# Node order within a quad of tiles: every fourth node to a tile, in a graph layer on one core

**Trace summary.** The page is one execution under the profiler, slowest core; times in us unless marked ns, Lnnn a source line. Parts: engine busy times, 40 slices in busy tenths (PEclk is TensorE's granted clock), DMA queues, the critical chain, the costliest instruction groups (busy, mean ns, idle before and its releaser), DMA issues.

```text
span 2006.7 us, 48976 instructions
## 1 busy us (share of the span) xinstructions
PE 1815.2 (90%) x12255; PEld 1628.6 (81%) x12255; DVE 1527.9 (76%) x2425; ACT 679.4 (34%) x846; POOL 1463.0 (73%) x1552
## 2 busy tenths in 40 slices
PE   7899999998889899999898899888998998998997
PEld 6788888788788888888787788777887887887886
DVE  7588887777667788887777787777787777777775
ACT  4333333333333333333333333333333333333332
POOL 0677777777777777777777777777777777777774
PEclk9999999999989999999999999999999999999998
DMA  8766666666666667766666666666666666666663
GB/s 260 240 178 172 177 176 172 168 168 167 168 156 167 167 172 178 175 173 177 169 169 168 167 169 173 171 170 168 168 168 168 169 176 169 169 168 168 167 169 95
DMA packets 157555, 345.59 MB, mean 172 GB/s; under 512 B 39670, under 2 KB 82996, under 8 KB 157268
## 3 DMA queue, kind: packets, MB, share of 16 engines
q0 software_dynamic: 73200, 199.98, 38.4%
q1 hardware_dynamic: 77876, 139.15, 26.2%
q10 hardware_dynamic: 6192, 3.29, 0.7%
HBM read 326.26 MB, written 16.00 MB: 171 GB/s over the span
## 4 chain that ended last, share of the span: by engine, by line
PE 29%; POOL 27%; issue 13%; DMA 12%; DVE 10%; ACTq 4%; ACT 4%; SPq 1%; POOLq 0%; DVEq 0%
POOL gath L740 26%; PE zp L982 11%; DMA gath<-src_table,idx 10%; PE mp L1003 6%; PE sum_p L1015 5%; DVE zp L866 4%; PE mp L995 4%; ACTq L672 3%; ACT sig L793 3%; DVE acts L879 2%; DVE lhs L841 2%; PE mp L441 2%; PE zp L447 1%; ACTq L669 1%; DVE msgs L889 1%
## 5 line engine op out<-in xcount | busy, mean ns | idle before, releaser
L740 POOL DMA_INDIRECT gath<-src_table,idx x1525 | 1445.2, 948 | 516.5 <-issue 442.4
L982 PE MATMUL zp<-rhs,lhs 128*128 128x256 f32 x3126 | 748.1, 383 | 5.4 <-DMA rhs<-dst_table 5.4
L982 PEld LDWEIGHTS zp<-rhs,lhs 128*128 128x128 f32 x3126 | 571.5, 193 | 68.4 <-DMA rhs<-dst_table 5.5
L866 DVE TENSOR_TENSOR zp<-zp,gath 128x1024 f32<-128x1024 f32 (+1 forms) x391 | 470.8, 1204 | 176.3 <-DMA gath<-src_table,idx 120.3
L793 ACT ACTIVATE sig<-zp 128x1024 f32<-128x1024 f32 x391 | 400.5, 1024 | 482.2 <-issue 226.6
L785 ACT COPY aT<-mp 128x512 f32<-128x512 f32 x391 | 229.0, 586 | 754.4 <-PE mp L995 742.7
L1003 PEld LDWEIGHTS mp<-w_square,aT 128*128 128x128 f32 x3126 | 422.5, 196 | 10.7
L1003 PE MATMUL mp<-w_square,aT 128*128 128x128 f32 x3126 | 421.5, 279 | 0.0
L1015 PE MATMUL sum_p<-hot,msgs 128*128 128x64 f32 x3126 | 397.4, 271 | 0.6 <-DVE msgs L889 0.6
L995 PE MATMUL mp<-ident,acts 128*128 128x128 f32 x1563 | 248.3, 282 | 157.1 <-DVE acts L879 156.4
L1015 PEld LDWEIGHTS sum_p<-hot,msgs 128*128 128x128 f32 x3126 | 385.1, 194 | 0.8 <-DVE msgs L889 0.8
(11 more groups left out here) (88 smaller groups left out, 342.6 us busy)
## 6 DMA issues: line engine op xcount, KB each, us to landing
lhs<-in_dst_rows SPq DMA_DIRECT2D x196, 256.0 KB
lhs<-in_e_ch SPq DMA_DIRECT2D x196, 256.0 KB
direct<-src_table ACTq DMA_DIRECT2D x2432, 1.0 KB
direct<-src_table SPq DMA_DIRECT2D x2432, 1.0 KB
gath<-src_table,idx POOLq DMA_INDIRECT x1525
rhs<-dst_table SPq DMA_DIRECT2D x196, 64.0 KB
src_table<-gath SPq DMA_DIRECT2D x12, 512.0 KB, 3.9
dst_table<-sig SPq DMA_DIRECT2D x6, 512.0 KB, 5.5
```

The source lines that it names most:

```text
L740: return pool.indirect_dma_start(out=to, out_offset=None, in_=table[:, :], in_offset=bass.IndirectOffsetOnAxis(ap=index, axis=0))
L866: last = nc.vector.tensor_tensor(z[:, 0:n, :], z[:, 0:n, :], gath[c % RING][:, tiles[0]:tiles[0] + n, :], ALU.add)
L982: last = nc.tensor.matmul(zp[b][:, i * 2 * D:(i + 1) * 2 * D], lhs[c % 2][:, t * P:(t + 1) * P], rhs[c % 2][:, :], start=(i % 2 == 0), sto ...
```

**Starting point.**

- time, median of 3 (lowest to highest): 2006.31 us (1999.48 to 2009.2)
- time of the profiled execution: 2008.77 us
- span of the profiled execution: 2006.7 us
- busy: TensorE, VectorE, ScalarE, GpSimd: 90%, 76%, 34%, 73%
- chain that ended last, largest shares: PE 29%, POOL 27%, issue 13%, DMA 12%, DVE 10%
- GpSimd's first gather, last gather's stretch: 54.9 us, until about 1964 us
- transfers, whole span: 345.59 MB in 157555 packets

**Task.**

```python
h = jnp.maximum(_layernorm(x, axis=-1), 0.0)
msg_in = jnp.concatenate([h[src], h[dst], e], axis=-1)
messages = jax.nn.silu(msg_in @ w1 + b1) @ w2 + b2
messages = messages * jax.nn.sigmoid(msg_in @ wg + bg)
agg = jax.ops.segment_sum(messages, dst, num_segments=n)
deg = jax.ops.segment_sum(jnp.ones((dst.shape[0],), h.dtype), dst, num_segments=n)
agg = agg / jnp.maximum(deg, 1.0)[:, None]
out = x + jax.nn.silu(jnp.concatenate([h, agg], axis=-1) @ wu + bu)
```

**Modification.** Within a full quad, tile t now holds the nodes n0 + t, n0 + t + 4, n0 + t + 8 and so on, instead of 128 nodes in a row. So partition p of a quad holds four neighbouring nodes, and its part of x (2 KB), of a table (4 KB) and of the output (2 KB) is one contiguous stretch of device memory. Tables and output hold the same rows at the same addresses as before. In the last stage the columns of `sums` are read with a step of four. The last, single tile is as before.

```diff
--- before.py
+++ after.py
@@ -2,6 +2,7 @@
 from concourse import mybir
 from contextlib import ExitStack
 
+ds = bass.ds
 N, E, D, ED = 6250, 200000, 128, 64
 P = 128
 TILES = 8
@@ -39,6 +40,11 @@
     return min(t * P, N - P)
 
 
+def tile_nodes(t):
+
+    return ds(node_start(t), P) if t == NTILES - 1 else ds(t // QUAD * QUAD * P + t % QUAD, P, QUAD)
+
+
 def quad_tiles(q):
     return range(QUAD * q, min(QUAD * (q + 1), NTILES))
 
@@ -93,7 +99,6 @@
     ALU = mybir.AluOpType
     ACT = mybir.ActivationFunctionType
     AX = mybir.AxisListType.X
-    ds = bass.ds
 
     src_table = nc.dram_tensor("src_table", [N, 2 * D], fp32, kind="Internal").ap()
     dst_table = nc.dram_tensor("dst_table", [N, 2 * D], fp32, kind="Internal").ap()
@@ -219,7 +224,7 @@
                 t0 = QUAD * q
                 if q < QUADS - 1:
                     eng.dma_start(xs[:, t0:t0 + QUAD, :],
-                                  x[t0 * P:(t0 + QUAD) * P, :].rearrange("(t p) d -> p t d", p=P)).then_inc(x_in[q], 16)
+                                  x[t0 * P:(t0 + QUAD) * P, :].rearrange("(p t) d -> p t d", p=P)).then_inc(x_in[q], 16)
                 else:
                     eng.dma_start(xs[:, NTILES - 1, :], x[N - P:N, :]).then_inc(x_in[-1], 16)
 
@@ -236,7 +241,7 @@
                     sp.wait_ge(staged, q + 1)
                     if len(quad_tiles(q)) == QUAD:
                         n0 = q * QUAD * P
-                        sp.dma_start(table[n0:n0 + QUAD * P, :].rearrange("(t p) c -> p t c", p=P),
+                        sp.dma_start(table[n0:n0 + QUAD * P, :].rearrange("(p t) c -> p t c", p=P),
                                      stage[q % 4].rearrange("p (t c) -> p t c", t=QUAD)).then_inc(stored[q % 4], 16)
                     else:
                         sp.dma_start(table[N - P + NODE_REPEATED:N, :], stage[q % 4][NODE_REPEATED:P, 0:2 * D]) \
@@ -584,8 +589,8 @@
                 if g >= 2:
                     pe.wait_ge(share_done, g - 1)
                 for t in range(QUAD * DEGREES[g], min(QUAD * DEGREES[g + 1], NTILES)):
-                    n0, o = node_start(t), (t - QUAD * DEGREES[g]) * SPARE
-                    last = nc.tensor.transpose((fixed, sp_)[g % 2][:, o:o + SPARE], sums[0:SPARE, 1, n0:n0 + P],
+                    o = (t - QUAD * DEGREES[g]) * SPARE
+                    last = nc.tensor.transpose((fixed, sp_)[g % 2][:, o:o + SPARE], sums[0:SPARE, 1, tile_nodes(t)],
                                                ident[0:SPARE, 0:SPARE])
                 last.then_inc(degree_T, 1)
 
@@ -595,8 +600,8 @@
                 if q >= 2:
                     pe.wait_ge(up_sum, q - 1)
                 for t in quad_tiles(q):
-                    n0, o = node_start(t), (t % QUAD) * D
-                    last = nc.tensor.matmul(mp[q % 2][:, o:o + D], sums[:, 0, n0:n0 + P], wu_mean, start=True, stop=True,
+                    o = (t % QUAD) * D
+                    last = nc.tensor.matmul(mp[q % 2][:, o:o + D], sums[:, 0, tile_nodes(t)], wu_mean, start=True, stop=True,
                                             skip_group_check=True)
                 last.then_inc(up_done, 1)
 
@@ -651,7 +656,7 @@
                 sp.wait_ge(final_done, q + 1)
                 if len(quad_tiles(q)) == QUAD:
                     n0 = QUAD * q * P
-                    sp.dma_start(out[n0:n0 + QUAD * P, :].rearrange("(t p) d -> p t d", p=P),
+                    sp.dma_start(out[n0:n0 + QUAD * P, :].rearrange("(p t) d -> p t d", p=P),
                                  u_out[q % 4][:, :].rearrange("p (t d) -> p t d", d=D)).then_inc(out_stored[q % 4], 16)
                 else:
                     sp.dma_start(out[N - P + NODE_REPEATED:N, :], u_out[q % 4][NODE_REPEATED:P, 0:D]) \
```

**Estimate beforehand.** GpSimd was taken as the bound from 55 to 1964 us, its 1525 gathers untouched by the change. The sum was 2006 - 5.5 (before the first gather) - 0.5 (after the last) = 2000 us, range 1993 to 2008.

**Effect.** Run time stayed within half a per cent, up by 0.37%.

| | before | after |
|---|---|---|
| time, median of 18 (lowest to highest) | 2003.52 us (1999.48 to 2009.2) | 2011.4 us (2009.86 to 2013.93) |
| ratio, 95% interval | | 1.0037 [1.0030, 1.0045] |
| profiled execution: span | 2006.7 us | 2008.0 us |
| first gather begins | 54.89 us | 50.81 us |
| last stage begins (first transpose of the degrees) | 1978.64 us | 1969.60 us |

The kernel is 0.37% slower. The two spans differ by only 1.3 us, and their parts say where: -4.1 us to the first gather, -5.0 us from there to the last stage, +10.3 us in the last stage.

What follows compares the result with a forecast made beforehand.

Steps and rivals of the forecast that it cites:

- gain of 5.5 us before the first gather: Start of the kernel: shorter x wait, staging-buffer wait and final table landing, from larger transfer pieces, together save 5.5 us.
- 0.5 us at the end: After the last gather: larger output stores give at most 1 us, on the last landing; counted as 0.5 us.
- at the same cost stay under GpSimd's pace: Last stage: weight loads reading every fourth column cost as before, sixteen in 1.86 us for two quads, so GpSimd's additions pace.
- the strongest way to the other side: Last stage: strided weight loads cost double, some 8 us over twelve quads, 3 us won at start: 2011 us; slower 0.05.
- ScalarE's wait for a staging buffer: Before the first gather: ScalarE idle 5.74 us for a buffer whose store was slow; half of that was to go.
- VectorE's wait for x: Before the first gather: VectorE waited 2.16 us for x; larger pieces were to shrink this by 1 to 2 us.
- The last store's landing: Just before the first gather: the source table's last store, 6.4 us of transfer, was to shrink by 1 to 2 us.
- GpSimd's gathers fill the middle: From 55 to 1964 us: 1525 gathers at 1.25 us each, 1906 us, bound the kernel, and the change leaves them untouched.

**Why the prediction was wrong.**

The forecast was 2000 us, between 1993 and 2008, from a gain of 5.5 us before the first gather, 0.5 us at the end, and no cost. Measured were 2011.4 us against 2003.52 us before, a ratio of 1.0037 [1.0030, 1.0045]. The sum started from 2006 us, the median of three executions; that of eighteen is 2.5 us lower.

**The main cause: weight loads that read every fourth float32 column.** The prediction took it that the loads with a step cost what they cost before, so that GpSimd's additions to x stay the pace of the last stage. The step that failed is "at the same cost stay under GpSimd's pace". In the last stage `sums` is the operand that is loaded into the array, and a column step of four makes each load of the update products last 330 ns (median) instead of 192, or take 236 ns of TensorE's time instead of 116 (in a row, at the full clock); the transposes that bring the nodes' degrees out of `sums` went from 64 to 120 ns. A quad's products, eight loads, then take 1.9 us, and GpSimd's addition of 1.27 us is no longer the pace: TensorE is. The last stage grew from 28.1 to 38.4 us. The original kernel with nothing but this step took 2014.74 us, 11.2 us more than it did without (ratio 1.0055 [1.0040, 1.0071]), and the changed kernel with its columns read in a row took 2001.92 us, 9.5 us less than the changed kernel. The prediction had named this as the strongest way to the other side, at 8 us and 2011 us in all. That 2011.4 us came out is in part luck: it counted from 2006 us, 2.5 us too high, and put the step at 8 us where the two runs show 9.5 and 11.2. A slowdown of 0.37% lies within the 0.5% to which the prediction gave 0.71; what failed are the cost, the direction and the time. No row before showed a load with a step, so nothing in them spoke for "the same cost". It also left out the transposes of the degrees: their three groups took 6.3 us instead of 3.5, 2.8 of the 10.3 us, and GpSimd's next addition waits for each group.

**The granted clock is not the cause.** It fell to 0.50 in parts of the last stage, but the changed kernel's loads followed each other every 233 ns at 0.50 and at 1.00, where loads in a row followed every 112 ns at 1.00 and every 213 ns at 0.50. So at the full clock the step costs 121 ns a load, and at the lower one 20.

**The gain before the first gather was over-sized.** Of the 5.5 us, 1.6 to 3.3 us came: 1.6 us from the original kernel to the one with the new transfers and columns in a row (2003.54 to 2001.92 us; the interval of the ratio, [0.9978, 1.0001], just includes no gain), 3.3 us from the original with the step alone to the changed kernel (2014.74 to 2011.4 us). By terms:

- ScalarE's wait for a staging buffer was to lose half of 5.74 us. It fell to 1.39 and 1.47 us in the two kernels with quad-wide pieces. But with the old transfers it was 2.36 us in another execution, so I estimate the term at about 1 us (2.36 less 1.4); it was sized on one execution's accident.
- VectorE's wait for x was to shrink by 1 to 2 us. It grew: 2.16 and 1.21 us with the old transfers, 3.11 and 2.87 us with the new. SyncE issued its ten x loads in 6.00 and 5.56 us instead of 10.62 and 10.09, so the 784 KB of source indices were issued at 7.5 and 6.9 us instead of 12.3 and 11.8, and the loads behind them earlier too. The node weights then took 6.9 and 6.7 us to land instead of 5.5 and 4.9; the median x load shows no difference (7.5 and 6.8 us against 7.0 and 6.9). That the early loads crowd out the x that VectorE waits for is not shown; it was not tried apart.
- The last store's landing was to lose 1 to 2 us. It lost 0.2: 6.4 us from its issue to the first gather with the old transfers in both executions, 6.2 us with the new in both.

**The end.** From the last store's issue to the end both profiles take 5.6 us, so the 0.5 us for larger output stores did not come. That store is the single tile's, which the change leaves as it was.

**What held.** GpSimd's gathers fill the middle, 1525 at 946 to 949 ns (medians) in every kernel, and the change does not touch them.

**What to carry to other kernels.**

A layout that makes transfers contiguous moves the step somewhere else; look where it lands, and price that place first. Here it landed on weight loads in the stage that no gather covers, while the transfers it improved were mostly behind other work. A wait that one profile shows at a rough spot of the start may be an accident of that execution: a second execution of the same instructions (here a run that changed only the last stage) gave 2.4 us where the first had given 5.7.

**What the runs showed of the hardware.**

- Weight loads of 128 x 128 float32 for the update products follow each other every 112 ns with columns in a row at the full granted clock and every 213 ns at the lower one; with a step of four columns every 233 ns at either; with a step of two every 118 and 213 ns. For the products this agrees with the Trainium skill (SBUF — State Buffer, Specifications (TRN2)), which says that SBUF has lines of 16 bytes and needs two hits in a line for full bandwidth: a step of two leaves two float32 columns in such a line, a step of four one. The agreement is a weak one for the step of two, since a load that is slowed to 112 ns would not show behind a product that takes 112 ns in a row.
- The transposes of the degrees, loads of 8 partitions x 128 columns, took 120 ns with a step of two as with four (with four at either clock, in the original kernel with the step alone), and 64 ns in a row. Here the measurement goes against that rule of the Trainium skill's page. Why the two kinds differ stays open, above all at a step of four, 233 against 120 ns.
- In the changed kernel with a step of two instead of four (pairs of tiles), the last stage is 4.2 us longer than with columns in a row. The transposes account for 2.6 us; and 36 of the products' loads began at the lower clock instead of 14, which at 95 ns each (213 less 118) is an estimated 2.1 us at most.
- The time from the first gather to the last stage, the same instructions in every kernel here, was 1923.8 and 1924.1 us in the two profiles where the gathers' median was 949 ns, and 1918 to 1920 us in the three where it was 946 ns. Over 1525 gathers 3 ns are 4.6 us, more than the whole gain of the start. Each kernel was profiled once, and the two longer stretches are those of the kernels that read columns in a row. The timed runs speak against the step as the cause: had it shortened the middle by 3.6 us, the original kernel with the step alone would have lost about 7 us (10.5 less 3.6), and it lost 11.2, at least 8.0 by its interval. And the two longer profiles were long executions of their kernels, 2008.77 and 2004.83 us against medians of 2003.52 and 2001.92, while the other three lay below their medians. So this looks like a difference between executions; no kernel was profiled twice to show it.

The gathers' lines, first before, then after:

```profile
L740 POOL DMA_INDIRECT gath<-src_table,idx x1525: 942/949/1134, 54.9 to 1964.1; - x191
```

```profile
L745 POOL DMA_INDIRECT gath<-src_table,idx x1525: 942/946/1131, 50.8 to 1956.6; - x191
```
